# Other places for the feed-forward's steps among the last units of the second attention

## What was changed

The order of the calls in the last stage is changed on PE, ACT and DVE. No step is added, dropped or altered.

```diff
@@ PE
             turn_weight(x13, 1)
-            spread_weights()
             newton(x14, 0, 1, NEXT)
             gate_queries(x13)
-            up(0)
+            spread_weights()
             newton(x14, 1, 0, TURN)
-            up(1)
             newton(x14, 1, 0, GRAM)
             newton(x15, 0, 0, TURN)
...
             newton(x15, 0, 0, NEXT)
+            up(0)
             newton(x14, 1, 1, SQUARE)
             newton(x15, 0, 1, TURN)
...
             turn_weight(x14, 1)
+            up(1)
+            newton(x15, 0, 1, NEXT)
             down(0)
-            newton(x15, 0, 1, NEXT)
             gate_queries(x14)
+            newton(x15, 1, 0, TURN)
             up(2)
-            newton(x15, 1, 0, TURN)
+            newton(x15, 1, 0, GRAM)
             down(1)
-            newton(x15, 1, 0, GRAM)
-            up(3)
             newton(x15, 1, 0, SQUARE)
             turn_mixed(x14)
             turn_weight(x14, 2)
             newton(x15, 1, 0, NEXT)
-            down(2)
+            up(3)
             output(x14)
             newton(x15, 1, 1, TURN)
-            down(3)
+            down(2)
             newton(x15, 1, 1, GRAM)
             newton(x15, 1, 1, SQUARE)
             turn_output(x14)
             newton(x15, 1, 1, NEXT)
             turn_weight(x15, 0)
+            down(3)
             turn_weight(x15, 1)
             up(4)
+            up(5)
             gate_queries(x15)
-            up(5)
             down(4)
...
             down(5)
+            turn_output(x15)
             up(7)
-            turn_output(x15)
             down(6)
             down(7)
@@ ACT
             silu_queries(x13)
-            gelu(0)
             newton(x14, 1, 0, TURN)
-            gelu(1)
             newton(x14, 1, 0, GRAM)
...
             newton(x15, 0, 1, TURN)
+            gelu(0)
             newton(x15, 0, 1, GRAM)
             keep_weight(x14, 0)
             keep_turned(x13)
+            gelu(1)
             square_weights(x14, 1)
             keep_weight(x14, 1)
             silu_queries(x14)
+            newton(x15, 1, 0, TURN)
             gelu(2)
-            newton(x15, 1, 0, TURN)
             newton(x15, 1, 0, GRAM)
             square_weights(x15, 0)
-            gelu(3)
             keep_mixed(x14)
             keep_weight(x14, 2)
             square_outputs(x14)
+            gelu(3)
...
             gelu(4)
+            gelu(5)
             silu_queries(x15)
-            gelu(5)
             keep_mixed(x15)
             keep_weight(x15, 2)
+            square_outputs(x15)
             gelu(6)
-            square_outputs(x15)
+            keep_turned(x15)
             gelu(7)
-            keep_turned(x15)
```

More of the change, by code:

```diff
@@ L2498, in _ @@
             grad_norm(x15, 0)
-            batch_weights()
             newton(x14, 0, 1, NEXT)
@@ L2506, in _ @@
             mix(x13)
-            weigh(0)
-            weigh(1)
             newton(x14, 1, 0, SQUARE)
@@ L2511, in _ @@
             newton(x14, 1, 0, NEXT)
+            batch_weights()
             newton(x15, 0, 0, SQUARE)
@@ L2519, in _ @@
             newton(x14, 1, 1, NEXT)
+            weigh(0)
             newton(x15, 0, 1, SQUARE)
             sum_weights(x14, 1)
-            add_results(0)
             newton(x15, 0, 1, NEXT)
+            weigh(1)
             weight_scale(x14, 1, 0)
@@ L2526, in _ @@
             mix(x14)
+            add_results(0)
             weigh(2)
-            add_results(1)
             newton(x15, 1, 0, SQUARE)
@@ L2531, in _ @@
             newton(x15, 1, 0, NEXT)
+            weight_scale(x15, 0, 0)
+            mean_output(x14)
+            add_results(1)
             weigh(3)
-            weight_scale(x15, 0, 0)
-            add_results(2)
-            mean_output(x14)
             weight_scale(x15, 0, 1)
@@ L2542, in _ @@
             weight_scale(x15, 1, 1)
+            add_results(2)
             weigh(4)
-            mix(x15)
             add_results(3)
             weigh(5)
+            mix(x15)
             add_results(4)
+            mean_output(x15)
+            norm_output(x15)
             weigh(6)
-            mean_output(x15)
             add_results(5)
-            norm_output(x15)
             weigh(7)
```

## The program it belongs to

```python
def newtonschulz5(G, steps=2):
    X = X / (norm(X) + 1e-07)
    for _ in range(steps):
        A = X @ X.transpose(0, 2, 1)
        Bm = b * A + c * (A @ A)
        X = a * X + Bm @ X
    return X
...
def _L1_ffn_ref(x, gate_W, W1, b1, W2, b2):     # x: 8 x 512 x 256 in its own shapes, here 8 x 256 x 256
    ...
    h = jnp.einsum('bsd,bkdf->bksf', x, W1g) + b1g[:, :, None, :]
    h = jax.nn.gelu(h, approximate=False)
    eo = jnp.einsum('bksf,bkfd->bksd', h, W2g) + b2g[:, :, None, :]
    return jnp.einsum('bk,bksd->bsd', topk_vals, eo)
...
x = x + _L1_attn_ref(xn, ...) + _L1_ffn_ref(xn, ...)
```

## Baseline

| | us |
|---|---|
| median of the timed runs | 1823.56 |
| the profiled execution | 1825.56 |
| its span | 1823.8 |
| PE busy | 1708.1 (94%) |
| DVE busy | 1491.5 (82%) |
| ACT busy | 1199.8 (66%) |
| GpSimd busy | 1102.9 (60%) |
| granted TensorE clock, 1720 to 1740 us, share of full speed | 1.00 |
| the same, 1740 to 1760 us | 0.81 |
| the same, 1760 to 1780 us | 0.94 |
| the same, 1780 to 1800 us | 0.91 |
| PE idle before TURN(x15, 0, 1) at 1757.30 us | 0.86 |
| PE idle before turn_weight(x15, 1) at 1790.17 us | 0.69 |

### Profiler output for the unedited kernel

The page is one execution under the profiler, slowest core; times in us unless marked ns, Lnnn a source line. Parts: engine busy times, 40 slices in busy tenths (PEclk is TensorE's granted clock), DMA queues, the critical chain, the costliest instruction groups (busy, mean ns, idle before and its releaser), DMA issues.

```text
span 1823.8 us, 41456 instructions
## 1 busy us (share of the span) xinstructions
PE 1708.1 (94%) x14070; PEld 1242.4 (68%) x14070; DVE 1491.5 (82%) x3496; ACT 1199.8 (66%) x2907; POOL 1102.9 (60%) x1148
## 2 busy tenths in 40 slices
PE   5999899999999999999999999999988778888878
PEld 4477557777777777677777767777767566666666
DVE  4422499999999999999999999999976688888843
ACT  1124467777777777777777777777753678777853
POOL 1510057777777777766666666666666568777831
PEclk8999999999999999999999999999986899999989
DMA  9323300110110101100001000000002000000032
GB/s 308 132 94 110 109 22 27 36 34 26 29 35 20 38 26 29 38 17 26 23 17 29 23 17 23 27 14 29 15 1 59 1 1 2 1 1 1 9 87 81
DMA packets 66096, 73.83 MB, mean 40 GB/s; under 512 B 10975, under 2 KB 54767, under 8 KB 65775
## 3 DMA queue, kind: packets, MB, share of 16 engines
q1 hardware_dynamic: 62919, 63.92, 12.1%
q0 software_dynamic: 3072, 8.65, 1.5%
HBM read 55.45 MB, written 17.10 MB: 40 GB/s over the span
## 4 chain that ended last, share of the span: by engine, by line
PE 83%; DVE 8%; ACT 5%; issue 2%; POOL 1%; SPq 1%; DMA 0%; ACTq 0%; POOLq 0%; DVEq 0%
PE banks L731 19%; PE banks L874 6%; PE banks L743 4%; PE banks L830 3%; PE banks L751 3%; PE banks L849 3%; PE banks L759 3%; PE banks L788 3%; PE banks L802 3%; PE banks L684 3%; PE banks L796 2%; PE banks L930 2%; PE banks L795 2%; PE banks L703 2%; PE banks L1006 2%
## 5 line engine op out<-in xcount | busy, mean ns | idle before, releaser
L731 PE MATMUL banks<-xnT,hw 128*128 128x512 f32 x768 | 414.8, 623 | 4.0 <-DVE cv L2011 4.0
L2052 DVE CAST_PREDICATED MM<-lmask,banks 128x512 bf16<-128x512 uint32 x384 | 270.9, 705 | 36.8 <-PE banks L796 32.3
L2011 DVE SCALAR_TENSOR_TENSOR cv<-banks,hc,cv 128x510 f32<-128x510 f32 (+2 forms) x384 | 283.6, 739 | 11.1 <-ACT cv L1427 6.4
L1477 ACT ACTIVATE T<-banks 128x256 bf16<-128x256 f32 x384 | 150.2, 391 | 144.8 <-PE banks L788 142.9
L2648 POOL TENSOR_TENSOR X<-X,yrow 128x512 f32<-128x512 f32 x128 | 163.4, 1277 | 68.4 <-ACT yrow L1509 68.4
L2612 POOL TENSOR_TENSOR kn<-nsum,half_pos 128x4 f32<-128x4 f32 x64 | 65.5, 1023 | 147.9 <-DVE nsum L2023 147.9
L796 PEld LDWEIGHTS banks<-MM,T 128*128 128x128 bf16 x1536 | 104.2, 98 | 64.4 <-issue 48.0
L795 PEld LDWEIGHTS banks<-T,MM 128*128 128x128 bf16 x1280 | 99.1, 97 | 65.4 <-ACT T L1477 63.2
L788 PEld LDWEIGHTS banks<-MM,Gb 128*128 128x128 bf16 x1536 | 79.1, 98 | 93.6 <-DVE MM L2052 54.5
L874 PE MATMUL banks<-ho,OT 128*128 128x256 f32 x512 | 142.7, 402 | 0.0
L2011 DVE SCALAR_TENSOR_TENSOR cv<-banks,hcv,cv 128x510 f32<-128x510 f32 (+2 forms) x192 | 140.9, 734 | 1.3 <-ACT cv L1427 1.2
(11 more groups left out here) (318 smaller groups left out, 4891.0 us busy)
## 6 DMA issues: line engine op xcount, KB each, us to landing
MM<-in_eye SPq DMA_DIRECT2D x64, 256.0 KB, 2.7
slot_rows<-zeros SPq DMA_DIRECT2D x1, 5304.0 KB, 21.0
xs<-slot_rows SPq DMA_DIRECT2D x13, 408.0 KB, 4.0
slot_out<-ye SPq DMA_DIRECT2D x13, 384.0 KB, 2.7
hw<-in_hw SPq DMA_DIRECT2D x16, 256.0 KB, 3.5
wT<-in_winit SPq DMA_DIRECT2D x8, 384.0 KB, 4.4
wgu<-in_wgu SPq DMA_DIRECT2D x1, 2816.0 KB
w1c<-in_ew SPq DMA_DIRECT2D x16, 176.0 KB
```

Source lines behind the costliest of these rows:

```text
L731: ins = pe.matmul(PROJ[t][:], hw[:, kk, t, :], xnT[:, kk, u.b * BLK:(u.b + 1) * BLK], start=(kk == 0), stop=(kk == KD - 1))
L1477: act.activation(strips(T1[:].rearrange("p i t -> p (i t)"), LEVELS[lv], 0, 1), grams_bank(u)[:, 0:TILES * 64].rearrange("p (k e) -> p k e ...
L2011: dve.scalar_tensor_tensor(o, y, taps_of(t)[:, TAPS - 1 - i:TAPS - i], o, ALU.mult, ALU.add).then_inc(dve_conv, 1)
L2052: dve.copy_predicated(dst, m, ps).then_inc(dve_mm, 1)
```

## Timing with the edit

The kernel needs nearly the same time, 0.38% less.

| | before | after |
|---|---|---|
| median of the timed runs, us | 1824.05 (1822.08 to 1824.94, 6 runs) | 1816.95 (1814.45 to 1819.27, 6 runs) |
| span of the profiled execution, us | 1823.8 | 1815.4 |
| PE idle before up(0), us | 2.15 | none |
| PE idle before up(1), us | 3.33 | none |
| up(1), 12 matmuls, us | 5.49 | 2.76 |

The ratio of after to before is 0.9962, with a 95% interval of 0.9949 to 0.9975: 7.1 us between the medians.

What follows compares the result with a forecast made beforehand. PE was taken to bound the last stage, by waits of the steps first in its list; 6.1 - 1.8 + 1.5 + 1.9 = 7.7 us gained, so 1815.8 us was predicted, between 1812.0 and 1820.0.

Steps and rivals of the forecast that it cites:

- First step of unit x15 earlier by 11.7 us: On PE, x15's first step starts near 1737.3 instead of 1748.97; with two ups of 2.8 us still due, 6.1 us gained.
- no Newton step gets past the waits: On PE, no Newton step of x14 or x15 passes the weight waits of up(0) and up(1); DVE and ACT idle too.
- PE waits there for the loads: At the last stage's first ups, up(0) waits 2.15 us for weights and up(1) another 3.33 us.
- 1.8 us lost to gelu(0): On ACT between TURN and GRAM of x15, gelu(0) takes 2.5 us while PE has about 0.7 us to do: 1.8 lost.
- 1.5 us gained where up(0) and down(3) cover waits: On PE, up(0) covers 0.86 us before TURN(x15, 0, 1), down(3) 0.69 us before turn_weight(x15, 1): 1.5 us gained.
- 1.9 us gained at the end: At down(6), the wait from 1811.43 to 1813.30 for gelu(7) and the copy of x15's output goes: 1.9 us gained.
- The low clock might come back at up(0): On PE, after short Newton steps with waits from 1737 to 1745, up(0) may run as up(1) did: 2.6 us lost.

## Review

### Why the prediction was right

The measured gain is 7.1 us where 7.7 had been forecast by its terms, and the time, 1816.95 us, lies within the range. The main cause is what the prediction named. Before, PE's list had the feed-forward's first two steps, up(0) and up(1), ahead of the Newton steps of the last two attention units, and PE stood 2.15 and 3.33 us at them until their weights landed, with up(1) then slowed by a low clock. With these two steps (and their followers on ACT and DVE) moved alone, the kernel was 5.0 us faster (interval 3.1 to 6.6); with everything else moved and these two left, 1.1 us (from 3.5 us faster to no gain). Together that is 6.1 of the 7.1 us, and the rest is within the intervals. Starting the same loads later cost the old order 4.3 us and the new order nothing.

Point by point:

- First step of unit x15 earlier by 11.7 us, less the two ups still to be done: 6.1 us. Right for the profiled execution of before: counted from the last step ahead of the moved ones, that step came at 15.88 us before and at 4.14 us after, 11.7 us earlier. But 11.7 us held a low clock that up(1) doesn't meet so fully each time: in a second execution of the same order up to there (the kernel with the end alone moved, which differs from the kernel before only behind up(6)) up(1) took 4.54 us instead of 5.49 and the step came at 14.58 us, which leaves 10.4 us, and with the ups at 2.64 and 2.60 us from their start to the next step's, 5.2 us gained. The prediction's words that no Newton step gets past the waits went a little far: the short TURN(x14, 1, 0) ran between the two, at 1739.58 us.
- That PE waits there for the loads was only part of it. When up(1) no longer needed a load but kept its place, the kernel was 2.7 us faster and PE still stood 1.53 us before it, for gelu(0) to free the PSUM banks that both ups write. The move cures both, which removing the load's wait can't.
- 1.8 us lost to gelu(0) between two copies of x15 on ACT. Right: the wait before SQUARE(x15, 0, 1) is 2.35 us after and 0.67 us in a trace of the old order whose clock is full there, 1.7 us more. The table load took 1.28 us; it began 0.02 us after the copy before it had ended, and the activation began 0.02 us after it. The Trainium skill, "ScalarE: Activation LUTs", section "What ACT_TABLE_LOAD costs", has 1283 ns for the load, which agrees with the 1.28 us here, and a drain of about 1380 ns more for each switch; here nothing of it is seen, the whole switch took 1.30 us, and the measurement decides.
- 1.5 us gained where up(0) and down(3) cover waits of 0.86 and 0.69 us. Both waits are gone from the trace of after, and they were worth more than the idle time printed beside them. From the Newton step NEXT(x15, 0, 0) to TURN(x15, 0, 1) it is 1758.94 - 1757.00 = 1.94 us in the kernel with the end alone moved, and 1749.12 - 1745.80 = 3.32 us after, of which up(0) takes 2.64: 1.26 us gained for 0.86. The stretch from SQUARE(x15, 0, 1) to turn_weight(x15, 1), with up(1) taken off where it lies inside, went from 28.50 us (1762.41 to 1790.91) to 27.56 (1754.27 to 1784.43, less 2.60): 0.94 us gained for 0.69. So the term is 2.2 us.
- 1.9 us gained at the end, where down(6) no longer waits for gelu(7) and the copy of x15's output behind it. The cause was right and the term was mis-sized: it is 0.96 us. The chain of waits shows only 8 of the 12 matmuls of up(7), and 1811.43, where those end, was taken for the end of up(7). The timeline has all 12, then turn_output, and 0.80 us of idle. With the end alone moved, the stretch from down(5) to down(6) went from 4.63 to 3.67 us.
- The low clock might come back at up(0). It did not, in the two traces of the new order: up(0) took 2.81 us in both, and from 1740 to 1800 us the granted clock after the change is 1.00 in each stretch. It did come back at up(1) in the kernel with the first two ups alone moved (4.25 us for the 12 matmuls, at the place where after has 2.76), so the risk was real.

The sum came out near the measured gain partly by luck. Sized against the kernel with the end alone moved, its terms are 5.2 - 1.7 + 2.2 + 1.0 = 6.7 us, and some 0.6 us more lie in steps that the prediction had no term for, 0.5 of it between the first step of x15 and NEXT(x15, 0, 0) (6.51 us there, 6.02 after); what that part is stays open. That makes the 7.3 us by which the two differ from NEXT(x14, 0, 1), the last step ahead of the moved ones, to the last output projection (82.73 us, the 0.96 us of the end added back, against 75.47). So the first term and the end were each counted 0.9 us too high, and the covered waits 0.7 us too low and the steps between not at all.

The profiled execution of before was slower still, by low clock in places where the prediction counted nothing. Its granted clock was 0.81, 0.94 and 0.91 in the windows of 20 us from 1740 to 1800 us. The same windows after (columns: stretch, its length, the busy time of PE, its weight loads, DVE, ACT and GpSimd with their instructions, granted clock, DMA share, GB/s):

```profile
1740.00:1760.00 20.00, 15.60 (x144) 12.57 (x141) 10.79 (x22) 13.46 (x25) 6.74 (x8) 1.00 0.41 110
1760.00:1780.00 20.00, 18.91 (x118) 14.79 (x116) 10.61 (x23) 9.39 (x20) 8.73 (x8) 1.00 0.35 100
1780.00:1800.00 20.00, 19.72 (x108) 16.11 (x109) 6.39 (x16) 8.58 (x19) 3.52 (x4) 1.00 0.38 113
```

The clock is below full in three windows before and in none of these after. In two other executions of the old order of these later steps (the kernel with the end alone moved, and the one whose up(1) needs no load) it was full from 1750 to 1800 us in one, and in the other, between 1740 and 1800 us, below full only from 1780 on, 0.91 over that stretch. Between the same two marks, a step ahead of the moved ones and the last output projection, the stage took 86.4 us before, 75.5 after, and 82.7 us in the execution with the end alone moved when the 0.96 us of the end are added back. So of the 10.9 us between the two profiled executions 3.6 are not the change: about 3.5 of them are low clock that another execution of the same order did not have, at up(1) and the step behind it (1.1 us), from TURN(x15, 0, 1) to down(0) (0.9) and from turn_weight(x15, 1) through up(4) (1.5). The other 7.3 us are the change, with about 1.8 us of low clock at up(1) among them, against 7.1 between the medians. How much low clock the timed executions without a trace met stays open.

### What to carry to other kernels

A step that waits for a load must not stand in an in-order engine's list ahead of a chain that could run; put it at the first gap of the chain behind the load's landing, and look in the trace at how much room is left there. Before pricing a wait, ask what the same step would wait for if that one went: here a PSUM bank held for 1.5 us stood behind the load's 3.3. Take the length of an idle time from the timeline of the engine, not from the ends of merged pieces of a chain; what its removal is worth is measured from the start of the step before to the start of the step behind (here 1.26, 0.94 and 0.96 us for idle times of 0.86, 0.69 and 0.80).

### What the runs showed of the hardware

The granted TensorE clock at one place differs from execution to execution of the same order. The 12 matmuls of up(1) took 5.49, 4.48 and 4.54 us behind a wait of 3.15 to 3.38 us at the old place, 2.86 and 2.83 us there with waits of 1.53 and 1.42 us, and at the new place 2.76, 2.75 and, behind the same steps, 4.25 us. The 12 matmuls of up(4), behind the same step and the same wait of 0.69 us, took 3.85 us in two executions and 2.79 in three. Over the 5.49 us of up(1) before, the granted clock was 0.50, which is the lower of its two levels, 1.2 GHz. The granted clock from 1740 to 1750 us is 0.66 before:

```profile
1740.00:1750.00 10.00, 6.45 (x27) 4.80 (x28) 2.06 (x6) 3.94 (x10) 0.00 (x0) 0.66 0.42 110
```

and 0.83 in the kernel with the end alone moved, which has the same order up to there:

```profile
1740.00:1750.00 10.00, 6.85 (x27) 5.30 (x26) 2.13 (x7) 3.45 (x7) 2.07 (x2) 0.83 0.40 110
```

PE had stood idle for a load ahead of up(1) in both, 3.33 and 3.15 us. The Trainium skill, "TensorE: Matmul & The Clock Gate", section "HAM oscillation — how this bites in real kernels", tells the same of a kernel whose matmuls wait for DMA and then run at the lower clock; the trace of before agrees, with 5.49 us for what takes 2.8 at 2.4 GHz.

The eight profiled executions reached the stage, after the same instructions (spread_weights apart), between 1730.95 and 1737.76 us. Such a spread of 6.8 us is as large as the whole gain, so one pair of traces gives the change's effect only between marks inside the stage, and only where the clock of both is compared.
